# Mixture-of-experts program: four edits at once to the attention's end, the zeros behind the experts, the routing and the linear stage

### What is the reference?

```python
# layer 0
q, k, v = x @ Wq.T, x @ Wk.T, x @ Wv.T          # rms norm with gains and rope on q and k
o = window_attention(q, k, v, pool, tables, lens)  # 8 heads of 64, window 256
a = o @ Wo.T
logits = clip(a @ gate_w.T, -50, 50)              # 8 experts
top_w, top_idx = top_k(logits, 2)
rw = softmax(top_w)
# each expert's matrix: W plus values added at 4096 masked cells
x = x + sum_k rw[k] * a @ M[top_idx[k]].T
# layer 1
h = x @ W.T + ((x @ A_b.T) @ B_b.T) * s_b         # an adapter of rank 16 for each sequence
probs = softmax(h @ gate_w)
score, idx = top_k(probs, 2)
score = score / sum(score)
combine = (score * onehot(idx)) * alpha
x = x + sum_e combine_e * (gelu(h @ fc1_e + b1_e) @ fc2_e + b2_e)
```

### What does the change do?

- `zero_ends` runs on two queues: SyncE writes the zeros of experts 0 to 3, ScalarE those of 4 to 7, and both wait only for their own start. The semaphore that releases them is signalled ahead of `tiles`, in a function of its own.
- The attention periods are written out instead of looped. From period 5 on, each has 11 adds of cells (before: 7 in period 5, from its third step, 10 in periods 6 and 7, and 5 behind the end). SyncE fetches pieces 2 to 5 ahead of its wait for bank 0 in period 5, and the others behind its loop.
- The last tile's projection goes to banks 2 and 3, gate half first; ScalarE copies the rows out and VectorE only clips the logits.
- Layer 1 chooses on logits: the softmax over 8 is replaced by the exponential of the gap between the two best, from which both weights are made. Equality and the multiplication by `rev` are one instruction for each tile.
- In the linear stage the 8 gate columns are appended to `w1_t` and `lora_b`, and the 520 columns are computed as 256 in one bank and 264 in another. ScalarE copies both halves and the logits.

```diff
@@ -144,9 +144,9 @@
         xa_t = [words(R3, 5120 + 128 * s, [P]) for s in range(2)]
-        w1_t = words(R3, 5376, [KC, D])
-        lora_a = words(R3, 7424, [KC, P])
-        lora_b = sb("lora_b", [P, D])
+        w1_t = words(R3, 5376, [KC, DG])
+        lora_a = words(R3, 5376 + KC * DG, [KC, P])
+        lora_b = sb("lora_b", [P, DG])
         zrow = sb("zrow", [P, DX // 2])
@@ -289,15 +288,18 @@
-            period(0, "first", 0, 0)
-            with eng.Fori(0, 2) as i:
-                period(2 * i + 1, "mid", 1, i)
-                period(2 * i + 2, "mid", 0, i)
-            period(5, "mid", 1, 2)
-            period(6, "mid", 0, 2)
-            period(NB - 1, "last", 1, 0)
+            for B in range(NB):
+                period(B, "first" if B == 0 else "last" if B == NB - 1 else "mid", B % 2, (B - 1) // 2)
         block = ctx.enter_context(nc.Block())
+
+        def zero_ends(eng, n, experts):
+
+            eng.wait_ge(S["r_end"], n)
+            for e in experts:
+                end = eng.value_load(end_i[0:1, e:e + 1], min_val=0, max_val=ROWS - P * NE)
+                eng.dma_start(rows_d[bass.ds(end, P), :].rearrange("p (h n) -> p h n", h=2),
+                              zrow[:].unsqueeze(1).broadcast_to([P, 2, DX // 2])).then_inc(S["zrows"], 16)
@@ -368,10 +370,12 @@
-            for b in range(NB - 1):
+            for b in range(NB - 2):
+                for m in range(2, 6) if b == 5 else ():
+                    sp.wait_ge(S["m_done"], m - 1)
+                    fetch_m(m)
                 sp.wait_ge(S["bk"], uses(b, "mid" if b else "first")["q0"] + 1)
-                if b < NB - 2:
-                    sp.dma_start(q_in, qb_v[:, b + 2, :, :]).then_inc(S["q_ld"], 16)
+                sp.dma_start(q_in, qb_v[:, b + 2, :, :]).then_inc(S["q_ld"], 16)
                 for c in ((2 * b, 2 * b + 1) if b < NB // 2 else ()):
@@ -379,19 +383,9 @@
                         fetch_m(m)
-                if b >= 5:
-                    for m in range(7 * (b - 5) + 2, min(7 * (b - 4) + 2, 16)):
-                        sp.wait_ge(S["m_done"], m - 1)
-                        fetch_m(m)
-
-            def zero_ends(n):
-
-                sp.wait_ge(S["r_end"], n)
-                for e in range(NE):
-                    end = sp.value_load(end_i[0:1, e:e + 1], min_val=0, max_val=ROWS - P * NE)
-                    sp.dma_start(rows_d[bass.ds(end, P), :].rearrange("p (h n) -> p h n", h=2),
-                                 zrow[:].unsqueeze(1).broadcast_to([P, 2, DX // 2])).then_inc(S["zrows"], 16)
-                sp.wait_ge(S["zrows"], 16 * NE * n)
+            for m in range(6, 16):
+                sp.wait_ge(S["m_done"], m - 1)
+                fetch_m(m)
@@ -416,7 +410,8 @@
-            zero_ends(1)
+            zero_ends(sp, 1, range(NE // 2))
+            sp.wait_ge(S["zrows"], 16 * NE * 1)
             sp.wait_ge(S["r_ok"], 1)
@@ -587,6 +583,8 @@
                 for t in (2 * b, 2 * b + 1):
+                    if t == NT - 1:
+                        po.wait_ge(S["e_row"], 2)
                     for c in range(2):
@@ -718,13 +716,14 @@
+            def half(x, b):
+                lo, hi = (0, D // 2) if x[0] == "a" else (D // 2, DG)
+                return chunks(ps[:, b, 0:hi - lo], lambda k: o_t[:, k, :], lambda k: w_o[:, k, lo:hi])
+
             def project(at, x):
...
                 wait(pe, bc, at[x])
-                if x[0] == "a":
-                    chunks(ps[:, 0, 0:D // 2], lambda k: o_t[:, k, :], lambda k: w_o[:, k, 0:D // 2]).then_inc(bk, 1)
-                else:
-                    chunks(ps[:, 0, 0:DG - D // 2], lambda k: o_t[:, k, :], lambda k: w_o[:, k, D // 2:DG]).then_inc(bk, 1)
+                half(x, 0).then_inc(bk, 1)
@@ -815,8 +814,9 @@
             tail(at, "1", 2 * NB)
-            project(at, "a1")
-            project(at, "h1")
+            pe.wait_ge(bc, at["o1"] + 1)
+            half("h1", 2).then_inc(S["e_in"], 1)
+            half("a1", 3).then_inc(S["e_in"], 1)
             count(at, NB)
@@ -846,6 +846,7 @@
             pe.wait_ge(S["w5"], 48)
+            pe.wait_ge(S["w1_ok"], 1)
@@ -868,14 +869,14 @@
                     wait(pe, S2["c_x2"][s], i)
-                    chunks(ps[:, 4 + s, :], lambda k: x1_t[s][:, k, :], lambda k: w1_t[:, k, :], last=False)
+                    chunks(ps[:, 4 + s, 0:D // 2], lambda k: x1_t[s][:, k, :], lambda k: w1_t[:, k, 0:D // 2], last=False)
                     if s == 1 and not first:
...
                     pe.wait_ge(S2["c_xe"][s], i + 1)
-                    pe.matmul(ps[:, 4 + s, :], xa_t[s], lora_b[:], start=False, stop=True).then_inc(S2["c_h"][s], 1)
-                    wait(pe, S2["c_lg"][s], i)
-                    chunks(ps[:, 6 + s, 0:NE], lambda k: x1_t[s][:, k, :], lambda k: w1_g[:, k, :], last=False)
-                    pe.matmul(ps[:, 6 + s, 0:NE], xa_t[s], b_g[:], start=False, stop=True).then_inc(S2["c_g"][s], 1)
+                    pe.matmul(ps[:, 4 + s, 0:D // 2], xa_t[s], lora_b[:, 0:D // 2], start=False, stop=True).then_inc(S2["c_h"][s], 1)
+                    chunks(ps[:, 6 + s, 0:DG - D // 2], lambda k: x1_t[s][:, k, :], lambda k: w1_t[:, k, D // 2:DG], last=False)
+                    pe.matmul(ps[:, 6 + s, 0:DG - D // 2], xa_t[s], lora_b[:, D // 2:DG], start=False, stop=True
+                              ).then_inc(S2["c_g"][s], 1)
                     if more:
@@ -964,7 +965,7 @@
                     ac.activation(eaw_t[:], ps[0:64, 7, 192:192 + NE], ACT.Copy)
-                    ac.activation(b_g[:], ps[:, 7, 128:128 + NE], ACT.Copy).then_inc(S["pre_c"], 1)
+                    ac.activation(lora_b[:, D:DG], ps[:, 7, 128:128 + NE], ACT.Copy).then_inc(S["pre_c"], 1)
                 squares(2 * n + 1)
@@ -1037,6 +1038,11 @@
             o_out(uses(NB, "after"), "1")
+            ac.wait_ge(S["e_lg"], 1)
+            ac.activation(a_rows[:, NT - 1, D // 2:D], ps[:, 2, 0:D // 2], ACT.Copy).then_inc(S["e_row"], 1)
+            ac.wait_ge(S["e_in"], 2)
+            ac.activation(a_rows[:, NT - 1, 0:D // 2], ps[:, 3, 0:D // 2], ACT.Copy).then_inc(S["e_row"], 1)
+            zero_ends(ac, 1, range(NE // 2, NE))
             ac.wait_ge(S["xs_sc"], 32 * NT)
@@ -1059,9 +1065,10 @@
                 if i == 0:
-                    ac.dma_start(w1_t, d["w1_t"].rearrange(chunked, p=P)).then_inc(S["w5"], 16)
+                    ac.activation(w1_t[:, :, D:DG], w1_g[:], ACT.Copy).then_inc(S["w1_ok"], 1)
+                    ac.dma_start(w1_t[:, :, 0:D], d["w1_t"].rearrange(chunked, p=P)).then_inc(S["w5"], 16)
                     ac.dma_start(lora_a, d["a_t"].rearrange(chunked, p=P)).then_inc(S["w5"], 16)
-                    ac.dma_start(lora_b[:], d["b_t"]).then_inc(S["w5"], 16)
+                    ac.dma_start(lora_b[:, 0:D], d["b_t"]).then_inc(S["w5"], 16)
             with ac.Fori(2 * KC, PAIRS - 1) as i:
@@ -1076,31 +1083,36 @@
                 ac.wait_ge(S2["c_h"][s], i + 1)
-                ac.activation(junk_a[:, s:s + 1], ident[:, 0:1], ACT.Copy)
-                ac.activation(x2_rows[:, 2 * i + s, 0:D], ps[:, 4 + s, :], ACT.Copy).then_inc(S2["c_x2"][s], 1)
+                ac.activation(x2_rows[:, 2 * i + s, 0:D // 2], ps[:, 4 + s, 0:D // 2], ACT.Copy)
+                ac.wait_ge(S2["c_g"][s], i + 1)
+                ac.activation(x2_rows[:, 2 * i + s, D // 2:D], ps[:, 6 + s, 0:D // 2], ACT.Copy)
+                if s == 0:
+                    ac.wait_ge(S["r_sel"], NB + i)
+                ac.activation(lg[:, s, :], ps[:, 6 + s, D // 2:DG - D // 2], ACT.Copy).then_inc(S2["c_x2"][s], 1)
...
                 ac.wait_ge(S["r_l"], i + 1)
-                ac.activation(lg[:].rearrange(flat), lg[:].rearrange(flat), ACT.Exp).then_inc(S["r_lexp"], 1)
+                ac.activation(ew[:, 0, :], diff[:], ACT.Exp).then_inc(S["r_lexp"], 1)
...
                         turned(i + 1, s)
+                    if s == 0 and (not isinstance(i, int) or i > 0):
+                        soft(i - 1)
                 ac.drain()
...
                 load_fc(fc2, fc2_v, 2 * i, S["fc2_d"])
-                soft(i)
                 load_fc(fc2, fc2_v, 2 * i + 1, S["fc2_d"])
...
                 outs(i)
-                soft(i)
             outs(NT // 2 - 1, False)
             soft(NT // 2 - 1)
+            zero_ends(ac, 2, range(NE // 2, NE))
             for s in range(2):
@@ -1464,9 +1476,12 @@
                     ve.drain()
-                    TT(t1[:], src[:], b3(best2[:, c, :]), ALU.is_equal)
-                    ve.drain()
-                    TT(t1[:], t1[:], rb(rev[:]), ALU.mult)
+                    if c == 1:
+                        gap = TT(diff[:], best2[:, 1, :], best2[:, 0, :], ALU.subtract)
+                        if layer == 1:
+                            gap.then_inc(S["r_l"], 1)
+                    for t in range(2):
+                        ve.scalar_tensor_tensor(t1[:, t, :], src[:, t, :], best2[:, c, t:t + 1], rev[:], ALU.is_equal, ALU.mult)
                     ve.drain()
```

(78 more changed lines are left out.)

### Where does the old version spend its time?

How to read it: one execution, slowest core, us unless ns; L and a number is a source line. 1 busy time by engine, 2 the same in 40 slices (tenths; PEclk the granted TensorE clock), 3 DMA queues, 4 the chain that set the end, 5 groups by cost and what they waited for, 6 DMA issues and landing times.

```text
span 1140.7 us, 18892 instructions
## 1 busy us (share of the span) xinstructions
PE 999.9 (88%) x5042; PEld 678.0 (59%) x5043; DVE 535.7 (47%) x2106; ACT 405.5 (36%) x1185; POOL 306.6 (27%) x250
## 2 busy tenths in 40 slices
PE   5999949899999899808889997999289999999994
PEld 2464447677777677604444445666167777777772
DVE  5768874455455677442334442555423333333331
ACT  3434313555565555301111111112124444444440
POOL 3000140357654141111334440233202221122221
PEclk9989956899999999958999998999689999999998
DMA  8756540354453343238787745884443333333330
GB/s 266 238 215 214 198 162 21 94 131 112 127 157 114 112 153 112 75 130 228 210 221 125 137 84 166 303 332 160 149 139 67 68 62 72 72 65 67 57 59 2
DMA packets 82417, 156.25 MB, mean 137 GB/s; under 512 B 16023, under 2 KB 28999, under 8 KB 80768
## 3 DMA queue, kind: packets, MB, share of 16 engines
q1 hardware_dynamic: 40336, 86.99, 23.2%
q0 software_dynamic: 25520, 45.11, 19.1%
q10 hardware_dynamic: 16512, 23.60, 6.5%
HBM read 94.05 MB, written 73.19 MB: 147 GB/s over the span
## 4 chain that ended last, share of the span: by engine, by line
PE 64%; DVE 14%; issue 8%; DMA 7%; DVEq 2%; ACT 2%; SPq 2%; POOL 0%; ACTq 0%; POOLq 0%
PE ps L630 44%; PE ps L711 7%; PE ps L636 4%; DMA acc<-R,tok_i 4%; PE ps L701 3%; PE ps L694 3%; DVE R L1334 1%; DVE R L1326 1%; DVE R L1344 1%; PE ps L875 1%; DMA R<-rows 1%; DVE R L1337 1%; ACT R L977 1%; SPq L392 1%; SPq L391 1%
## 5 line engine op out<-in xcount | busy, mean ns | idle before, releaser
L630 PE MATMUL ps<-R 128*128 128x128 f32 (+4 forms) x2640 | 676.4, 413 | 20.1 <-DMA R<-in_x_t 11.5
L630 PEld LDWEIGHTS ps<-R 128*128 128x128 f32 x2640 | 395.9, 194 | 259.3 <-issue 242.4
L636 PE MATMUL ps<-ident,R 128*128 128x128 f32 x504 | 77.8, 286 | 67.2 <-DMA R<-rows 54.4
L602 POOL DMA_INDIRECT out_x<-R,tok_i x39 | 60.9, 1562 | 252.2 <-DVEq L1773 165.1
L530 POOL DMA_INDIRECT rows<-R,slot_i x64 | 67.1, 1048 | 203.5 <-DVEq L1521 180.6
L636 PEld LDWEIGHTS ps<-ident,R 128*128 128x128 f32 x504 | 62.2, 152 | 94.9 <-issue 77.1
L711 PEld LDWEIGHTS ps<-R 128*128 128x128 f32 x768 | 96.4, 199 | 20.0 <-ACT R L993 16.6
L711 PE MATMUL ps<-R 128*128 128x64 f32 x768 | 99.4, 281 | 4.8 <-ACT R L993 4.8
L1410 DVE CUSTOM_DVE_ANT_0 R<-ps,R 128x384 f32<-128x384 f32 x128 | 66.0, 553 | 75.2 <-issue 75.0
L987 ACT ACTIVATE R<-R,nmx 128x384 f32<-128x384 f32 x128 | 77.5, 607 | 58.8 <-DVE nmx L1410 58.7
L602 POOL DMA_INDIRECT acc<-R,tok_i x39 | 60.6, 1553 | 128.4 <-DVE R L1675 123.3
(11 more groups left out here) (281 smaller groups left out, 924.8 us busy)
## 6 DMA issues: line engine op xcount, KB each, us to landing
R<-rows SPq DMA_DIRECT2D x78, 258.0 KB, 3.4
R<-in_fc ACTq DMA_DIRECT2D x16, 1024.0 KB, 5.6
m_buf<-R SPq DMA_DIRECT2D x8, 1024.0 KB, 5.1
R<-m_buf SPq DMA_DIRECT2D x16, 512.0 KB, 3.9
R<-acc SPq DMA_DIRECT2D x32, 256.0 KB, 5.4
rows<-zrow SPq DMA_DIRECT2D x16, 258.0 KB, 3.7
new_kv<-R SPq DMA_DIRECT2D x16, 256.0 KB, 2.1
qn<-R SPq DMA_DIRECT2D x16, 256.0 KB, 2.5
```

What stands on the lines that cost most here:

```text
L602: po.indirect_dma_start(out=sums[s], out_offset=bass.IndirectOffsetOnAxis(ap=tok_i[:, s:s + 1], axis=0), in_=y_sb[s], in_offset=None, boun ...
L630: m = pe.matmul(out, lhs(k), rhs(k), start=(k == 0 and first), stop=(k == KC - 1 and last))
L636: m = pe.transpose(out[:, k * P:(k + 1) * P], src[:, k * P:(k + 1) * P], ident[:])
```

### What were the times without the change?

| | |
|---|---|
| median of 3 runs | 1144.94 us (1142.48 to 1145.2) |
| the profiled execution | 1142.49 us, its span 1140.7 us |
| TensorE matmul busy | 999.9 us (88%), weight loads 678.0 us (59%) |
| VectorE, ScalarE, GpSimd busy | 535.7, 405.5, 306.6 us |
| linear stage, 700 to 790 us | matmuls busy in all of it, granted clock 1.00 |
| attention's end, 480 to 525 us | matmuls busy 11.54 of 45.00 us, granted clock 0.62 |
| linear stage's end, 790 to 830 us | matmuls busy 14.64 of 40.00 us, granted clock 0.72 |
| a half projection (256 columns, 8 instructions) in attention, the piece at 476.10 us | 1.78 us |
| the same piece of the chain in four periods running | at 331.26, 365.89, 407.34 and 442.28 us |
| one add of cells (L1447), 32 in all | 1.08 us, the last at 504.3 us |
| busy share of the 16 DMA engines, 730 to 745 us | 0.97, at 351 GB/s |
| GpSimd's last four scatters of layer 0 | issued from 492.18 to 496.93 us |
| `row_i` (L1558) and `ex_i` ready, layer 0 | 497.8 us |
| first transpose of layer 0's experts, of layer 1's | 517.48 us, 831.38 us |

### What happened to the run time?

The edit saved 2.8% of the run time.

The changed kernel takes 1112.03 us (median, 1108.59 to 1115.67) against 1143.8 us beside it: a ratio of 0.9723, 95% interval 0.968 to 0.9765, so 31.7 us less. The profiled execution took 1114.8 us, its span 1111.8 us, 28.9 us less than the span before.

The account below looks back on a forecast made before the run. The change was taken to act in four places on the path that sets the end, the linear stage being bound by matmuls. Terms of -5, -15, -11 and -7 sum to -38, from 1144.9 to 1107 us, range 1097 to 1119.

Parts of the forecast that it names:

- The wait in period 5: Attention's period 5: adds wait 5.07 us for a fetch; -6 us, about 1 us back for moved adds, so -5.
- the second term: Attention's end, to the last zeros: -12.5 us from early adds and split writes, -2.5 from the last projection, together -15.
- Four writes on each queue: Zeros after end_i: at attention's end 5.3 us of issue, 3.2 of landing; at the linear stage's end 5.6 us saved.
- The last projection without VectorE between its halves: Attention's end: dropping VectorE's copies between the last projection's halves gives another 2.5 us.
- The linear stage: Linear stage, bound by matmuls: gate pieces go, halves cost more; 0.75 us per tile, 16 tiles 12 us, taken as 11.
- The choice on logits: Linear stage's end: the choice without softmax and normalisation saves about 1.5 us, within a term of -7.
- The feared loss to code written out instead of looped: Written-out periods, with repeated weight loads and ScalarE stalls, eat all gain: about 1150 us; chances 0.02 same, 0.01 slower.

### Why was the prediction right in its total, and where its steps missed?

The main cause of the 31.7 us is two things, each measured alone on the kernel before. Folding the gate columns into two halves of 256 and 264 columns gave 16.7 us, because the linear stage is bound by matmul work. Doing the adds of cells earlier and fetching their pieces ahead gave 13.0 us, because VectorE no longer waits for the third piece in period 5 and because SyncE is free for the zeros when `end_i` is ready. The two add up to 29.7 us. Splitting the zeros over two queues gave nothing that the times can tell: with one queue again the changed kernel took 1115.43 us, against 1111.12 us beside it, with ratios to the kernel before of 0.9735 and 0.973. The choice on logits and the new last projection were not run alone.

The total forecast, 1107 us, was 5 us low, and the time, 1112.03 us, lies within the range. That it came so near is in part luck: of the 10.9 us forecast for the split the profiles show only 1.4 and 2.6 us, while the linear stage gave 3.9 us more than forecast and the periods of attention 2.3 us more.

**The wait in period 5.** In period 5 VectorE's adds waited for a fetch that took 5.07 us. The forecast was 6 us less and 1 us back for more adds in later periods. Measured with the adds alone: 6.1 us less in period 5, and 0.5 and 0.8 us back in periods 6 and 7. Mechanism and size were right. With the whole change period 7 was 2.4 us shorter than with the adds alone (32.27 against 34.66 us), which the forecast did not have. 1.8 us of it is one projection at a higher TensorE clock, told below.

**SyncE held by its fetches.** This was part of the second term, and it is where that term's gain came from. Before, `end_i` stood at 492.03 us, and SyncE was still serving the adds; it first read an address at 499.82 us, right after the add that freed the buffer for its last fetch. The chain of waits of the kernel before:

```profile
498.45 0.98 DVE R L1447
...
499.45 0.32 SPq L369
...
499.82 0.49 SPq L391
```

With the adds early it read one 0.2 us after `end_i`, and `end_i` to the first expert's transpose fell from 25.45 to 19.39 us, with all eight writes still on SyncE.

**Four writes on each queue: the step that failed.** The forecast took 5.3 us of issue off at attention's end and 5.6 us at the end of the linear stage, and kept the landing of 3.2 us that the last write had. The issue time did fall: at attention's end the last write was issued 6.8 us after `end_i`, in place of 11.6 us in the changed kernel with all eight writes on SyncE. But it landed 8.2 us later in place of 3.7. At the end of the linear stage `end_i` to landed zeros was 14.7 us in the kernel before and 15.1 us in the changed kernel, where 5.6 us less was forecast. The landing of 3.2 us was that of writes issued 1.3 us apart: in the kernel before, the 16 DMA engines were 0.59 busy from 500.0 to 513.5 us. With `end_i` and the zeros closer together, four scatters of 258 KB each fall in the same window. In the changed kernel these and the eight writes of 258 KB are 3.1 MB, and the 16 engines were 0.82 and 0.80 busy over the two windows from the first issue to the last landing (span, then busy time and count by engine, granted clock, DMA share, GB/s):

```profile
483.00:497.30 14.30, 0.00 (x0) 0.00 (x0) 4.24 (x20) 0.00 (x0) 3.21 (x4) 0.50 0.82 222
782.60:797.30 14.70, 0.00 (x0) 0.00 (x0) 4.45 (x22) 3.90 (x3) 3.94 (x4) 0.50 0.80 219
```

Doubling the bytes of zeros, issued as fast, moved the last landing by 7.0 and 7.5 us. That shows that with two queues the engines' own time sets the end. With one queue it is mostly the issue, 11.6 of 15.3 us and 11.6 of 16.6 us, and from `end_i` to the first transpose the two come out within 1.5 us of each other at either place. The Trainium skill has this in the page "DMA: Bandwidth & Descriptors", section "Rules for kernel authors": spreading transfers over issuing engines does not help bandwidth, as they share the same 16 DMA engines, and only saves issue time. The trace agrees: at attention's end issue fell by 4.9 us, and the landing grew by 4.6 us.

In sum the forecast for the way from `end_i` to the zeros at attention's end was 12.5 us less, from 21.4 us. It was 6.4 us less (15.0 us). With one queue it was 6.1 us less (15.3 us), so nearly all of it is SyncE's earlier start.

**The last projection without VectorE between its halves.** Forecast 2.5 us less. From the 264-column piece behind period 7 to `end_i` it was 15.93 us before and 13.49 us after, 2.4 us less. Two later profiles with the same projection and choice show 13.5 us; in one more the last halves ran in part at the lower clock and it was 14.6 us. The stretch also holds the choice's merged instructions, and the two were not measured apart.

**The linear stage: right mechanism, term mis-sized.** The forecast was 0.75 us for each tile, rounded down to 11 us in all. It priced the halves at 1.78 and 1.85 us, from a piece in attention that it took to have 256 columns; the trace shows 264 in it. In the stage itself the halves took 1.73 and 1.78 us, against 3.44 us for the whole. `lora_b` took 0.43 to 0.54 and 0.45 us in place of 0.86 to 0.96 us, 1.01 us of gate pieces went, and the transposes behind them took 0.44 us in place of 0.49. So a step of two tiles went from 13.65 us in the kernel before:

```profile
750.52 5.36 PE ps L630 x24
...
764.17 5.36 PE ps L630 x24
```

to 11.70 us, which makes 15.6 us in eight steps. The profile of the changed kernel shows 14.9 us.

The forecast also took 1 us off for memory traffic, and there the size was about right. From the stage's third step on the chain of waits runs through three loads of sums:

```profile
711.08 10.38 DMA R<-acc
...
723.47 8.99 DMA R<-acc
...
735.24 9.70 DMA R<-acc
```

From 700 to 750 us the 16 DMA engines were busy all the time, at 365 GB/s. VectorE's choice came late behind these loads, and the two steps in which TensorE waited for it took 12.16 and 12.24 us, about 1 us in all. In a repeated profile, and with the fold alone, TensorE did not wait in the steps; with the bytes of zeros doubled one step took 15.41 us.

**The choice on logits.** Forecast 1.5 us less behind the last matmul; it was 1.8 us (8.6 to 6.8), read from the stretch and not measured alone. Inside the steps it gave nothing, as the fold alone reached the same 11.70 us.

**Given back.** The stage of layer 0's experts took 2.5 us more in the changed kernel's profile (179.33 against 176.87 us). The fold alone and the adds alone do not bring it (176.51 and 176.77 us); three more profiles of the changed kernel and its two variants have 178.3 to 178.7 us. The first pair of experts starts with a granted clock of 0.50 in either kernel, and its first eight matmul instructions of 512 columns took 6.45 us in place of 5.49. What makes the difference was not isolated. The feared loss to code written out instead of looped did not come: both kernels reach period 5 at the same time, 365.89 and 365.83 us.

### What carries over to other kernels?

Before splitting a run of transfers over two queues, add up what all transfers in that window, other engines' too, need of the DMA engines: a landing time read from transfers that are issued slowly need not hold when they come together (3.2 us became 8.2 here). Where a queue also serves a producer (fetches that wait for adds), look at when it is free for the urgent transfer; 6 us lay there, and at most 1.5 us at a place in the split. In a stage whose matmuls run without a gap, removing small instructions can pay even if a large one has to be cut in two for it: here ten small ones went for 0.07 us more in the halves, and a tile took about 1 us less.

### What did the runs show of the hardware?

TensorE's clock in the last attention period differed between kernels whose matmul work is the same there. By stretch (span, busy time and count by engine, then granted clock, DMA share, GB/s), in the kernel before, in the kernel before with the adds of cells early, and in the changed kernel:

```profile
468.00:476.10 8.10, 7.05 (x38) 5.88 (x38) 3.58 (x18) 2.47 (x7) 4.31 (x4) 0.79 0.42 146
```

```profile
464.00:473.10 9.10, 8.76 (x42) 7.41 (x42) 3.04 (x20) 2.52 (x7) 3.84 (x4) 0.62 0.28 107
```

```profile
462.00:468.70 6.70, 5.72 (x42) 5.10 (x41) 3.00 (x19) 2.43 (x7) 2.73 (x3) 1.00 0.19 73
```

In the first two the granted clock fell to its lower level, 1.2 GHz, for a part of the stretch, and in the third it stayed at 2.4 GHz. The projection of half a tile, eight instructions of 256 columns, shows it: 3.68 us before, 3.78 us with the adds alone, and 1.99 us in the changed kernel. It is no chance of one execution: in the kernel before with the fold alone it took 3.57 us, and in three more profiles (the changed kernel again, with one queue for the zeros, and with twice their bytes) it took 1.99 us each time. Ahead of this piece TensorE had waited for VectorE's choice and then for its placing: 1.67 and 0.80 us before, 1.28 and 0.34 us with the adds alone, 1.23 and 0.72 us in the changed kernel, where each of the two is a little shorter than before. The waits with the adds alone were shorter still in sum and the clock fell, so their length by itself does not decide it; what does stays open. Of the edits, neither the adds nor the fold raises the clock there; the choice's merged instructions are also in this period, but were not run alone. The 1.7 us between 3.68 and 1.99 were part of the gain in period 7.

With the feed-forward experts' weights loading beside the sums and the scatters, the linear stage's steps kept TensorE busy at its full clock while the 16 DMA engines were 0.80 busy over 80 us, at 293 GB/s:

```profile
690.00:770.00 80.00, 79.35 (x447) 69.25 (x447) 40.61 (x268) 19.20 (x59) 23.72 (x25) 1.00 0.80 293
```

In the same stage, with the bytes of zeros doubled, TensorE waited once, for 1.85 us, after it had been busy at its full clock, and the granted clock was 0.65 over the 4.9 us that followed: eight instructions of 264 columns took 3.02 us, where they took 1.94 us in the other steps.
